# Moving operand tiles of a mixture-of-experts kernel by 32 and 64 bytes, and one ring of PSUM banks for its expert products

### What does this kernel compute?

```python
# attention: heads joined, then the out weights
return jnp.einsum('bto,od->btd', o, wo)

# cond2: one expert of 8 for each sequence
expert = jnp.argmax(opcode_onehot, axis=-1)
up = jnp.einsum('bsd,bhd->bsh', x, wu) + bu[:, None, :]
gate = jnp.einsum('bsd,bhd->bsh', x, wg) + bg[:, None, :]
hidden = jax.nn.silu(up) * gate
out = jnp.einsum('bsh,bdh->bsd', hidden, wd) + bd[:, None, :]

# ffn: two experts of 8 for each token, capacity 640
h = jnp.einsum('ecd,edf->ecf', exp_batches, W1)
inp, gate = jnp.split(h, 2, axis=-1)
h = jax.nn.gelu(inp, approximate=False) * gate
exp_out = jnp.einsum('eci,eid->ecd', h, W2)
```

### Which lines change?

`behind(base, n)` moves the counter to the next offset that is `n` bytes past a multiple of 256 counted from `base`. The weights of the second sequence's first expert, which lay behind a 32-byte tile of biases, now begin at a multiple; `folded_bias` (32 bytes) moves from ahead of the keys, queries, values and out weights to behind them. The hidden tiles of the first expert stay 64 bytes past a multiple, those of the routed experts (`expert_hidden_hi` and `_lo`, on a multiple before) go there and are placed behind the input tiles. The routed experts' down units take their banks from the same ring of six as the up units, in place of banks 6 and 7 in turn.

```diff
-    use("work", [(n,) for n in (0, 1, 2, 3, 6, 7) * 2 + (0, 1, 2, 3)])
+    use("work", [(n,) for n in (0, 1, 2, 3, 6, 7)])
     use("turn3", [(4,), (5,)])
-    use("down3", [(6,), (7,)])
...
     def down_expert(e):
         for j in range(ST):
-            product("down3", "w2", e, j)
+            product("work", "w2", e, j)
...
+    LINE = 256
+
+    def behind(base, n):
+        top[0] += (base + n - top[0]) % LINE
...
     cmask = sb("cond_mask", [P, KD, D])
-    fbias = sb("folded_bias", [P, 8])
     brow = sb("bias_row", [1, 2, FH])
...
     vbias = sb("value_bias", [P, NH])
+    fbias = sb("folded_bias", [P, 8])
...
     for b in range(B):
+        behind(phase_top, 0)
         wBh.append(sb("expert0_hi", [P, W0N], F32R))
...
     hidH, hidL = [], []
+    behind(phase_top, 64)
     for _ in range(2):
         hidH.append(sb("hidden_hi", [P, HT, CH], F32R))
...
-    heH, heL = sb("expert_hidden_hi", [P, IT, CAP], F32R), sb("expert_hidden_lo", [P, IT, CAP], F32R)
     xeH, xeL, xe_at = [], [], []
     for _ in range(2):
         xe_at.append(top[0])
         xeH.append(sb("expert_in_hi", [P, KD, CAP], F32R))
         xeL.append(sb("expert_in_lo", [P, KD, CAP], F32R))
+    xe_end = top[0]
+    behind(phase_top, 64)
+    heH, heL = sb("expert_hidden_hi", [P, IT, CAP], F32R), sb("expert_hidden_lo", [P, IT, CAP], F32R)
     got_at = top[0]
```

More of the change, by code:

```diff
@@ L974, in program @@
     hot = sb("slot_is_of_token", [P, ST, CH], F32R)
-    assert top[0] <= got_at
+    assert top[0] <= xe_end
     top[0] = xe_at[(G - 1) % 2]
     y7H, y7L = sb("last_y_hi", [P, ST, D], F32R), sb("last_y_lo", [P, ST, D], F32R)
-    assert top[0] <= got_at
+    assert top[0] <= xe_end
     top[0] = parts_at
```

### Where does the old version spend its time?

The page is one execution under the profiler, slowest core; times in us unless marked ns, Lnnn a source line. Parts: engine busy times, 40 slices in busy tenths (PEclk is TensorE's granted clock), DMA queues, the critical chain, the costliest instruction groups (busy, mean ns, idle before and its releaser), DMA issues.

```text
span 938.3 us, 13194 instructions
## 1 busy us (share of the span) xinstructions
PE 924.2 (98%) x4895; PEld 776.6 (83%) x4895; DVE 529.7 (56%) x972; ACT 446.8 (48%) x831; POOL 269.6 (29%) x243
## 2 busy tenths in 40 slices
PE   8999999999999999999999999999999999999998
PEld 4768868888799999998888888888888888888786
DVE  6754453586756766686565564334333335788544
ACT  3666565433355455574344344353343342345775
POOL 1533221220265765653420153042140230010000
PEclk9999999999999999999999999999999999999999
DMA  8030001202355444432513003003003002000011
GB/s 297 29 113 23 24 0 68 79 23 96 66 143 144 145 134 148 130 101 79 180 34 135 23 23 136 0 1 135 1 1 135 0 27 109 1 1 1 0 45 46
DMA packets 22193, 67.49 MB, mean 72 GB/s; under 512 B 4514, under 2 KB 11954, under 8 KB 19314
## 3 DMA queue, kind: packets, MB, share of 16 engines
q1 hardware_dynamic: 16546, 40.15, 11.8%
q0 software_dynamic: 5440, 26.50, 9.6%
q10 hardware_dynamic: 144, 0.00, 0.0%
HBM read 55.09 MB, written 9.45 MB: 69 GB/s over the span
## 4 chain that ended last, share of the span: by engine, by line
PE 87%; DVE 5%; issue 2%; ACT 2%; DMA 2%; POOL 0%; SPq 0%; ACTq 0%; DVEq 0%; POOLq 0%
PE banks L1087 18%; PE banks L1089 18%; PE banks L1088 18%; PE banks L1320 5%; PE banks L1322 5%; PE banks L1321 5%; PE banks L1179 3%; PE banks L1163 2%; PE banks L1372 2%; PE banks L1371 2%; PE banks L1170 2%; PE banks L1359 1%; PE banks L1358 1%; PE banks L1133 1%; DMA weight_stage<-in_cond_w 1%
## 5 line engine op out<-in xcount | busy, mean ns | idle before, releaser
L1087 PE MATMUL banks<-input_hi,mlp_hi 128*128 128x512 f32 x376 | 147.7, 393 | 0.0
L1089 PE MATMUL banks<-input_hi,mlp_lo 128*128 128x512 f32 x376 | 146.5, 390 | 0.0
L1088 PE MATMUL banks<-input_lo,mlp_hi 128*128 128x512 f32 x376 | 146.3, 389 | 0.0
L1582 ACT CAST hidden_hi<-hidden 128x512 fp32r<-128x512 f32 x96 | 59.6, 621 | 161.5 <-DVE hidden L1987 110.3
L2177 POOL TENSOR_TENSOR mlp_lo<-weight_stage,mlp_hi 128x768 fp32r<-128x768 f32 x32 | 58.9, 1841 | 172.6 <-ACT mlp_hi L1556 172.6
L1993 DVE TENSOR_TENSOR hidden_lo<-hidden,hidden_hi 128x512 fp32r<-128x512 f32 x96 | 66.4, 692 | 62.0 <-ACT hidden_hi L1582 61.7
L1987 DVE SCALAR_TENSOR_TENSOR hidden<-banks,L_expert_weight,gelu 128x512 f32<-128x512 f32 x64 | 48.1, 751 | 84.9 <-PE banks L1089 81.8
L1576 ACT ACTIVATE gelu<-banks 128x512 f32<-128x512 f32 x96 | 57.3, 597 | 63.7 <-PE banks L1089 63.6
L1089 PEld LDWEIGHTS banks<-input_hi,mlp_lo 128*128 128x128 f32 x376 | 70.6, 188 | 14.8
L1088 PEld LDWEIGHTS banks<-input_lo,mlp_hi 128*128 128x128 f32 x376 | 70.6, 188 | 14.4
L1087 PEld LDWEIGHTS banks<-input_hi,mlp_hi 128*128 128x128 f32 x376 | 70.6, 188 | 14.3
(11 more groups left out here) (333 smaller groups left out, 2174.7 us busy)
## 6 DMA issues: line engine op xcount, KB each, us to landing
weight_stage<-in_packF SPq DMA_DIRECT2D x8, 1536.0 KB, 8.1
weight_stage<-in_shared SPq DMA_DIRECT2D x2, 3072.0 KB, 10.3
expert_output<-y_rows SPq DMA_DIRECT2D x40, 128.0 KB, 2.1
weight_stage<-in_cond_w SPq DMA_DIRECT2D x4, 512.0 KB, 5.6
residual<-in_xT SPq DMA_DIRECT2D x4, 512.0 KB, 11.2
first_half_swapped<-first_half SPq DMA_DIRECT2D x16, 128.0 KB, 2.1
routed_input<-x_rows SPq DMA_DIRECT2D x16, 128.0 KB, 1.7
weight_stage<-in_ffn_w SPq DMA_DIRECT2D x2, 1024.0 KB, 8.3
```

Source lines behind the costliest of these rows:

```text
L1087: pe.matmul(o, wh, dh, start=(i == 0), stop=False)
L1088: pe.matmul(o, wh, dl, start=False, stop=False)
L1089: last = pe.matmul(o, wl, dh, start=False, stop=(i == len(terms) - 1))
L1582: act.copy(hiD[n % 4][:, :], prod_t[n % 2][:, :]).then_inc(done)
```

### How long did it take before?

| | |
|---|---|
| median of three runs | 939.68 us |
| the profiled execution, its own time | 939.6 us |
| its span in the trace | 938.3 us |
| TensorE matmuls busy | 924.2 us, 98%, 4895 of them |
| TensorE weight loads busy | 776.6 us, 83% |
| VectorE, ScalarE, GpSimd busy | 529.7, 446.8, 269.6 us |
| granted TensorE clock | 1.0 over the span |
| chain that ended last: TensorE's share | 87% |

### What happened to the run time?

The edit hardly moved the run time (-0.32%).

The change makes the kernel faster: 936.23 us median of 11 runs (935.64 to 938.14) against 939.53 us, a ratio of 0.9968 with a 95% interval of 0.9959 to 0.9977. That is 3.0 us less by the ratio (2.2 to 3.9) and 3.3 us less by the medians. The profiled executions differ by as much: 939.6 us with a span of 938.3 before, 936.23 us with a span of 935.0 after. One of the eleven runs of the kernel before was slow, 1022.62 us, and is not in the ratio.

The account below looks back on a forecast made before the run. The prediction took TensorE, busy 98% of the span, to bound the kernel. Its terms 0.4 + 0.25 + 0.95 + 0.7 = 2.3 us off 939.7 gave 937.4, stated as 937.5 us, range 936.2 to 939.0.

Parts of the forecast that it names:

- the fourth: Routed experts' down products: one ring of six banks instead of two alternating takes nearly all of 0.7 us idle time.
- TensorE bounds the whole span: Whole kernel: TensorE, busy 98%, leads the chain of waits; a shorter matmul brings the end nearer by as much.
- The second sequence's first-expert weights: 128x512 products of the second sequence's first expert: 32 bytes out of the offset saves 3 to 5 ns in 96 matmuls, 0.4 us.
- The out weights: Out weights' products: moved from 32 bytes onto the line, 395 ns goes near 390 in 48 matmuls, 0.25 us.
- The keys, queries and values: Their plain fp32 products: they also move onto the line, forecast at no change.
- The hidden tiles of the routed experts: Routed experts' down products: hidden tiles at 64 bytes instead of 0 save 2 ns in each of 480 matmuls, 0.95 us.
- The ring of six banks: Routed experts' down products: no longer alternating between two banks takes nearly all the 0.7 us idle time from row-out copies.
- The 300 ns of the first product of a row: Down products: the first behind the transposes is long wherever one stands, not because of the bank, so these stay.
- The way to the other side: Routed experts' w2 reads: the hidden tiles' offset costs 5 ns in each of 480, plus 2.4 us, 940.7 us; slower given 0.05.

### Why was the prediction right, and which term was too small?

The forecast was 937.5 us, 2.2 less than before and most likely faster by over 0.2%; measured are 936.23 us and 3.0 to 3.3 less. The time lies only 0.03 us inside the low end of the range of 936.2 to 939.0: the direction and three of the four terms were right, and that the fourth, taken at half its size, did not carry the time out of the range was luck.

**TensorE bounds the whole span, so each shorter matmul brings the end nearer by as much.** Right. It was busy for 98%, and the same last matmul starts 3.4 us earlier; behind the routed experts less than 0.1 us of the lead is lost.

**The second sequence's first-expert weights, 32 bytes off, cost 3 to 5 ns in 96 matmuls, 0.4 us.** Right: the durations went from 395 to 390 and 389 ns, start to start from 233 to 227, and these products gained 0.6 us. One small term was left out. The second sequence's hidden tiles lay at 64 bytes, but their weights at 32, so the two were 32 bytes apart in the kernel before and 64 after. That took the down products of this expert from 117.7 to 116.8 ns from start to start, about 0.1 us in all.

**The out weights would give 0.25 us.** Right in kind: 395 to 389 ns, about 0.2 us by the starts. With these two moves alone, and the old banks and hidden tiles, the kernel took 938.74 us, a ratio of 0.9992 (0.9982 to 1.0002), and the lead at the routed experts was 0.7 us. The keys, queries and values on the line changed the pace of none of their products, as forecast; one start among them came 0.15 us later, which took back most of what the out weights had given, and no run shows why.

**The hidden tiles of the routed experts, moved to 64 bytes past the line, would take 280 instead of 282 ns, 0.95 us.** Right, though the ground was only a look at another stage's tiles. Inside the units the starts moved together from 119.2 to 117.1 ns, and 480 times 2.1 ns is 1.0 us; the eight down stretches (the time from first to last down product of each expert) show 0.8. Put back on the line in the same place, with all else as in the kernel after, the products took 282 ns again and the kernel 936.99 us.

**The ring of six banks would take the 0.7 us of booked idle time.** This is the term that was mis-sized: with the ring alone the down stretches shortened by 1.4 us, and the kernel took 937.94 us against 939.45, a ratio of 0.9986 (0.9976 to 0.9995). The step that failed is "the idle time that the row-out copies caused is 0.7 us in all". That column begins to count at the modelled end of the last matmul. A 256-wide matmul lasts 0.28 us in the record while the next one could start after 0.12, so a wait behind such a one is booked 0.16 us short, and a wait shorter than that is not booked at all. In the seventh routed expert the start behind the long bank wait came 0.78 us after the last one, 0.66 late, and 0.50 was booked. A second part is not in the column either: the start behind such a wait came after 0.22 us instead of 0.12. So this expert lost 0.93 us where 0.50 was booked, and the eighth lost 0.24 with nothing booked. The wait in the fourth, behind short transposes, was booked in full (0.24). The page "Perfetto Trace Analysis" of the Trainium skill warns of something near to it in its section "Identifying the Most-Contended Engine": the busy share of matmuls is not a good measure of how close a kernel is to its limit, because they are pipelined. The two traces agree, with 98% busy before and after and 3.3 us between them.

**The 300 ns of the first product of a row are not the bank's and stay.** Nearly right: 298 with the ring alone, 297 with all. The small rest was the banks': the first product behind a bank wait was long too, with 0.39 us, where no transpose stood ahead of it.

**The way to the other side: the offset is bad for the wide reads and costs 5 ns in each of the 480.** It did not happen at 64 bytes, and not at 32 either, where the same products took 280 to 281 ns and the kernel 936.87 us in one execution.

The main cause of the measured gain, outright: 1.4 us from banks, in the three routed experts in which VectorE copied the rows out late; 0.8 us from the 64 bytes between hidden tiles and weights; 0.7 us from the 32 bytes taken out of two sets of weights. That is 2.9 us of the 3.3 between the spans; the rest is no more than the wait for gathered rows in the first routed expert, which was 0.9 us before and 0.6 after, and 0.2 to 0.9 in other traces. By the times alone, the part of the 64 bytes (0.7 us) and of the 32 bytes (0.7 us) are each no larger than their intervals; the traces' starts carry them.

Two sections of the Trainium skill bear on the offsets. "TensorE: Matmul & The Clock Gate", in "What happens when you issue a matmul", says that TensorE's connection to SBUF has two independent read ports, one for the streamed operand and one for the weight load. By that the place of one tile against the other should not matter. Here it does: moving one by 32 or 64 bytes against the other changes the pace of most products by 1 to 9 ns each. The measurement decides, though no run shows that it is at the ports that the two meet. The same page says in "Back-to-back issue gap" that the spacing in a stream of weight loads and matmuls is set by both. The traces fit this without proving it: at the same shape and a granted clock of 1.0 the spacing is 227 ns with both tiles on one line and 233 with 32 bytes between them.

What stays open is why. That a weight load meets the streaming of the matmul ahead of it fits one observation: when only the low weights of the shared layer were 32 bytes off, the product ahead of theirs was slowed no less than their own (396 and 394 ns; from start to start 235 and 232, against 226 and 227), and the third stayed at 389. No run took the weight load apart from the stream, so this was only argued.

### What carries over to other kernels?

Count what a wait costs TensorE from start to start, less the usual distance, and not by the idle column. Where matmuls are 0.28 us long and 0.12 us apart, 0.7 us of booked idle time stood for 1.4 us in all, and one ring over all free banks won them. Where TensorE streams fp32r matmuls, look at the distance between the resident and the streamed tile modulo 256 bytes, the line that this kernel counts by: a 32-byte tile that slips in between cost the 512-wide products 6 ns each, and a tile laid out from the other end of SBUF changes its distance when anything in front grows. Whether 256 is the right modulus was not tested; the distances tried were 0, 32 and 64 bytes past a multiple of it, and 32 short of one.

### What did the runs show of the hardware?

- The distance between the operands counts and not the address. With everything moved by 32 bytes, the products whose two tiles moved together kept their durations; those with one tile that stayed went from 389 to 395 ns at 512 columns.
- What a distance does differs from product to product. The runs do not tell whether it is the width that decides or which operand is resident. At 512 columns 32 bytes cost 5 to 6 ns in each matmul. At 256 columns with the hidden tiles resident, 32 bytes gave 1 ns and 64 gave 2 (119.2, 118.0 and 117.1 ns from start to start); the first expert's down products of the second sequence agree, with 117.7 ns at 32 bytes and 116.8 at 64. At 256 columns with the weights resident and the inputs 64 bytes further on, the mixed products went from 119.8 or 119.9 to 115.3 or 115.4 ns from start to start, while at 384 columns the spacing stayed at 173 to 174 ns.
- That last move, the inputs of the routed experts at 64 bytes too, was not timed against the others: one execution took 935.92 us, and nearly all of its lead of 1.4 us ahead of the last expert was lost again in that expert, most of it to a wait for a combined row.
